# Gate of a second mixture of experts on one 2048-token chunk, with its normalisations inside the last image of the involution, and the last three stages in one program

### What does this kernel compute?

```python
# layer 0: x = x + conv(ln_c(x)); t = t + moe0(ln_t(t))         (not touched)
# layer 1:
def _L1_conv_ref(x, w_v, w1, gn_gamma, gn_beta, w2, b2):       # involution
    t = relu(group_norm(d4_1x1(x, w1), gn_gamma, gn_beta, cmid))
    ...                                                        # wv: a 3 x 3 kernel per pixel, from t
    xv = d4_1x1(x, w_v)
    pats = unfold_patches(xv, 3)
    return (wv * pats).sum(axis=4)                             # nine taps

def _gate(x2, gate_w, gate_b):
    scores = sigmoid(x2 @ gate_w.T)
    s = (scores + gate_b).reshape(T, G, E // G)                # G = 8 groups of 2 experts
    top_groups = top_k(top_k(s, 2)[0].sum(-1), 4)[1]
    ...                                                        # K = 8: both experts of the 4 best groups
    w = w / w.sum(-1, keepdims=True) * 2.5
    return w, idx

def _moe_forward(x2, gate_w, gate_b, w1, w3, w2):
    w, idx = _gate(x2, gate_w, gate_b)
    pos = rank of the token among those that chose its expert
    xb = zeros((E, 256, DIM)).at[flat_e, pos].set(x_rep, mode='drop')
    h = silu(xb @ w1) * (xb @ w3)
    yb = h @ w2
    return (yb.at[flat_e, pos].get(mode='fill', fill_value=0.0) * w).reshape(T, K, DIM).sum(1)

x = x + _L1_conv_ref(_ln_c(x), ...)
t = _to_tokens(x)
t = t + _moe_forward(_ln_t(t), ...)
```

### What was edited?

The gate and the experts become functions that write into the involution's own engine programs, so no block ends between the three stages. The involution's buffers move into parts of the gate's two large arrays that the first 2048 tokens don't use. The normalisations of those tokens (four blocks of 512) are put between the taps of the last image on TensorE and VectorE, and behind its images on ScalarE. The gate takes 2048 tokens at once: one instruction where there were four, the comparison of groups as 14 comparisons of slices without the tie mask, and separate sums (`marks`) of the tokens taken after each 512. VectorE's adding of the last image's own taps moves behind the selection of groups. The gate's and the experts' loads are issued in the midst of the involution; the two later activation table loads go. The unit pairs of the experts keep their code.

```diff
+CB = 4
+CHUNK, CT = CB * BLOCK, CB * BT
+GATE_AT = (3, 4, 6, 7)
+def gate_experts1(nc, env, ctx, a, out, S, sq, rs, y_rows):
+    def route_tensor(pe, n):
+        pe.wait_ge(G["xn_ready"], n * CB + CB + 2)
+        for b in range(CB):
+            ...
+            for s in range(b * BT, b * BT + BT):
+                mm = pe.matmul(logits[:, s * E1:(s + 1) * E1], rows[:, s % BT * P:(s % BT + 1) * P], gate_w[:, :], start=True, stop=True)
+            mm.then_inc(G["logits_ready"], 1)
+        pe.wait_ge(G["cleared"], 4)
+        pe.wait_ge(G["sel_ready"], n + 1)
+        pe.matmul(rank, env.idf[:, :], before(CT), start=True, stop=False)
+        for s in range(CT):
+            if s < CT - 1:
+                pe.matmul(rank[:, s + 1:, :], env.ones16[:, :], sel[:, s:s + 1, :].broadcast_to([P, CT - 1 - s, G1]), start=False, stop=False)
+            pe.matmul(rank[:, s, :], env.ltri[:, :], sel[:, s, :], start=False, stop=(s == CT - 1))
+        pe.matmul(marks, env.idf[:, :], before(CB), start=True, stop=False)
+        for s in range(CT):
+            mm = pe.matmul(marks[:, s // BT:, :], env.ones16[:, :], sel[:, s:s + 1, :].broadcast_to([P, CB - s // BT, G1]),
+                           start=False, stop=(s == CT - 1))
+        mm.then_inc(G["rank_ready"], 1)
+        pe.wait_ge(G["wp_ready"], n + 1)
+        pe.wait_ge(S["summed"], IMAGES * OWN_ADDS)
+        for s in range(CT):
+            mm = pe.matmul(turned[s // BT][:, s % BT * P:(s % BT + 1) * P], parts[:, s, :], env.idb[:, :], start=True, stop=True)
+            ...
+    def normalized(dve, m, q):
+        dve.wait_ge(G["rs_ready"], m + 1)
+        dve.tensor_tensor(block(XN, m), cent[q], half(rs, q), ALU.mult).then_inc(G["xn_ready"], 1)
+        def select(n):
+            ...
+            for g in range(G1):
+                own = lambda k: group[:, :, g:g + 1].broadcast_to([P, CT, k])
+                if g > 0:
+                    dve.tensor_tensor(above[:, :, g, 0:g], group[:, :, 0:g], own(g), ALU.is_ge).then_inc(G["compared"], 1)
+                if g < G1 - 1:
+                    dve.tensor_tensor(above[:, :, g, g + 1:], group[:, :, g + 1:], own(G1 - 1 - g), ALU.is_gt).then_inc(G["compared"], 1)
+            ...
+        select(0)
+        meanwhile()
+        weigh(0)
+        count(0)
+        ...
+        chunks(dve, later)
         # in the involution's programs
@@ sync
             for n in range(FIRST_IMAGES + 2):
                 reload(n, n % 2)
+            tail.sync[0](sp)
...
             sp.wait_ge(S["sent"], 16 * (IMAGES - FIRST_IMAGES))
+            tail.sync[1](sp)
@@ gpsimd
+            tail.gpsimd[0](pool)
...
             pool.tensor_tensor(grid(image(X, last)), grid(image(X, last)), pool_sum[last % 2][:, :, :], ALU.add).then_inc(S["pool_summed"], 1)
+            tail.gpsimd[1](pool)
@@ tensor
+            def last_body(n, q):
+                tap(n, q, 0)
+                pe.wait_ge(S["own_joined"], 16 * FIRST_IMAGES)
+                tap(n, q, 1)
+                tail.center(pe, 0, 0)
+                tail.center(pe, 1, 1)
+                tap(n, q, 2)
+                tail.variance(pe, 0, 0)
+                tap(n, q, 3)
+                tail.variance(pe, 1, 1)
+                tap(n, q, 4)
+                tail.center(pe, 2, 0)
+                tap(n, q, 5)
+                tail.center(pe, 3, 1)
+                tail.variance(pe, 2, 0)
+                tap(n, q, 6)
+                tail.variance(pe, 3, 1)
+                tap(n, q, 7)
+                tap(n, q, 8)
...
             images(pe, body)
+            tail.tensor(pe)
@@ scalar
             images(act, body)
+            for m in range(CB):
+                tail.norm(act, m, m % 2)
+            tail.scalar(act)
@@ vector
+                    if isinstance(n, int) and n == IMAGES - 1 and k in GATE_AT:
+                        tail.normalized(dve, GATE_AT.index(k), GATE_AT.index(k) % 2)
...
-            last = IMAGES - 1
-            dve.wait_ge(S["summed"], IMAGES * OWN_ADDS)
-            dve.tensor_tensor(grid(image(X, last)), grid(image(X, last)), own_sum[last % 2][:, :, :], ALU.add).then_inc(S["summed"], 1)
+            def join_last():
+                last = IMAGES - 1
+                dve.wait_ge(S["summed"], IMAGES * OWN_ADDS)
+                dve.tensor_tensor(grid(image(X, last)), grid(image(X, last)), own_sum[last % 2][:, :, :], ALU.add).then_inc(S["summed"], 1)
+            tail.vector(dve, join_last)
-def phase_gate1(nc, env, a):
...
-                with maybe_loop(engine, r * (FIRST_BLOCKS // 2), end) as i:
-                    for q in range(2):
-                        body(i * 2 + q, q)
...
-def phase_experts1(nc, env, a, out):
...
```

More of the change, by code:

```diff
@@ L51 @@
 BT, BLOCKS = BLOCK // P, TOKENS // BLOCK
[L52 to L55, removed]
+CB = 4
+CHUNK, CT = CB * BLOCK, CB * BT
+CHUNKS = TOKENS // CHUNK
+FIRST_IMAGES = CHUNK // PIX
+STEPS1 = 17
 UNIT1 = BLOCK // 2
+GATE_AT = (3, 4, 6, 7)
 WSCALE = 32.0
@@ L725, in phase_tokens0 @@
         parts = [Y[0:E0, rest0 + (4 + k) * C // 2:rest0 + (5 + k) * C // 2].bitcast(BF16) for k in range(3)]
+        env.row_table = Y[0:1, rest0 + 2 * HALF:rest0 + 2 * HALF + 2 * P].bitcast(I32)
         biasrow = W[:, :].rearrange("p (e n) -> p e n", n=WCOLS)[:, :, 4 * H0:4 * H0 + C].bitcast(BF16)
@@ L1175, in phase_involution, with later_xn, later_wt @@
         sb = lambda n, s, d=F32: ctx.enter_context(nc.sbuf_tensor(f"iv_{n}", s, d))
+        free = [CHUNK, CHUNK]
+        def later_xn(*shape):
+            first, free[0] = free[0], free[0] + shape[0] * shape[1]
+            return env.XN[:, first:free[0]].rearrange("p (a b) -> p a b", b=shape[1])
+        def later_wt(size, dtype):
+            first, free[1] = free[1], free[1] + (size if dtype is F16 else 2 * size)
+            return env.WT[:, first:free[1]].bitcast(dtype)
         wv, w1, gavg = sb("wv", [P, C]), sb("w1", [P, P]), sb("gavg", [P, P])
-        w2, w2b, gn = sb("w2", [P, TAPS, P]), sb("w2b", [P, TAPS]), sb("gn", [P, 2])
-        wa, wb = sb("wa", [P, TAPS, P], F16), sb("wb", [P, TAPS, P], F16)
-        got = [sb(f"got{q}", [P, TPI, C]) for q in range(2)]
+        w2b, gn = sb("w2b", [P, TAPS]), sb("gn", [P, 2])
+        w2 = later_wt(TAPS * P, F32).rearrange("p (k o) -> p k o", k=TAPS)
+        wa, wb = (later_wt(TAPS * P, F16).rearrange("p (k o) -> p k o", k=TAPS) for _ in range(2))
+        got = [later_xn(TPI, C) for q in range(2)]
         sq, rs, y = (sb(n, [P, PIX]) for n in ("sq", "rs", "y"))
[L1181 to L1187, removed]
+        unread = [later_wt(PIX, F16) for k in range(2)]
+        ct = [later_wt(PIX, F16) for q in range(2)]
+        xv = [later_wt(PAD * PAD, F32).rearrange("p (h w) -> p h w", w=PAD) for q in range(2)]
+        pool_part = [later_xn(SIDE, SIDE) for k in range(POOL_TAPS)]
+        pool_sum = [later_xn(SIDE, SIDE) for q in range(2)]
+        own_part = later_xn(SIDE, SIDE)
+        own_sum = [later_xn(SIDE, SIDE) for q in range(2)]
         t = sb("t", [P, 32])
+        tail = gate_experts1(nc, env, ctx, a, out, S, sq, rs, y)
         D = env.psum
@@ L1337, in rows @@
                 center(n, 1)
+            def last_body(n, q):
[17 more added lines that the diff above has]
+                tap(n, q, 8)
             def body(n, q, ahead):
                 first = isinstance(n, int) and n == 0
+                if isinstance(n, int) and n == IMAGES - 1:
+                    last_body(n, q)
+                    return
                 tap(n, q, 0)
@@ L1466, in _ @@
             dve.sem_inc(S["split_ready"], 1)
+            tail.begin(dve)
             dve.sem_inc(S["product_ready"], 2)
@@ L1775, in phase_experts1 @@
-def phase_experts1(nc, env, a, out):
-    X, XN, WT, served = env.X, env.XN, env.WT, env.served
-    with ExitStack() as ctx:
-        names = "up_ready sig_steps mid_ready down_ready x_done sent".split()
-        S = {n: ctx.enter_context(nc.semaphore(f"e1_{n}")) for n in names}
-        sb = lambda n, s, d=F32: ctx.enter_context(nc.sbuf_tensor(f"e1_{n}", s, d))
-        sig, u, h = ([sb(f"{n}{q}", [P, UNIT1]) for q in range(2)] for n in ("sig", "u", "h"))
-        A, B, spread_w, y = ([env.psum[i][:, q * HALF:q * HALF + UNIT1] for q in range(2)] for i in range(4))
-        block = ctx.enter_context(nc.Block())
-        def cols(buf, n, q):
-            return buf[:, bass.ds(n * BLOCK + q * UNIT1, UNIT1)]
-        def group_steps(engine):
-            finals = [engine.value_load(env.finals1[0:1, g:g + 1], min_val=g, max_val=(g + 1) * BLOCKS - 1) for g in range(G1)]
-            return [(finals[g - 1] + 1 if g else 0, finals[g]) for g in range(G1)]
-        @block.sync
-        def _(sp):
-            last = sp.value_load(served[0:1, G1:G1 + 1], min_val=G1, max_val=G1 * BLOCKS)
-            wait_apart(sp, S["x_done"], last * 2 + 2, env.passed)
-            count = sp.value_load(env.sends[0:1, 0:1], min_val=FIRST_IMAGES, max_val=IMAGES)
-            with sp.Fori(0, count) as n:
```

(81 more changed lines are left out.)

443 lines of the change are left out of this document (248 added, 195 removed).

### Where does the old version spend its time?

How to read it: one execution, slowest core, us unless ns; L and a number is a source line. 1 busy time by engine, 2 the same in 40 slices (tenths; PEclk the granted TensorE clock), 3 DMA queues, 4 the chain that set the end, 5 groups by cost and what they waited for, 6 DMA issues and landing times. The chain is left out here.

```text
span 1207.1 us, 34845 instructions
## 1 busy us (share of the span) xinstructions
PE 1042.3 (86%) x9825; PEld 714.2 (59%) x9826; DVE 918.1 (76%) x2170; ACT 787.9 (65%) x2046; POOL 564.6 (47%) x438
## 2 busy tenths in 40 slices
PE   7957698877699999999999999289999999946698
PEld 2322354444599999999999999134344444313464
DVE  5669588787677777777787777159999999964587
ACT  6866499998277777777777777166566666603475
POOL 0024047577366433333333333547898898990000
PEclk9979899998699999999999999699999999975599
DMA  7200033222133111111111111213444544332000
GB/s 223 68 0 0 3 115 102 86 69 64 36 102 96 55 46 47 48 45 40 42 43 39 44 41 40 86 35 70 110 102 118 139 114 110 90 87 90 0 1 36
DMA packets 65069, 80.98 MB, mean 67 GB/s; under 512 B 10505, under 2 KB 51101, under 8 KB 64848
## 3 DMA queue, kind: packets, MB, share of 16 engines
q1 hardware_dynamic: 51696, 46.96, 13.6%
q0 software_dynamic: 13280, 32.73, 10.8%
HBM read 36.60 MB, written 28.88 MB: 54 GB/s over the span
## 5 line engine op out<-in xcount | busy, mean ns | idle before, releaser
L590 ACT ACTIVATE Y<-ps 128x256 f16<-128x256 f32 x584 | 223.7, 383 | 127.2 <-PE ps L544 92.9
L487 POOL DMA_INDIRECT expert_out<-Y x152 | 149.5, 984 | 272.8 <-DVE Y L656 242.1
L636 DVE SCALAR_TENSOR_TENSOR Y<-ps,Y 128x256 f16<-128x256 f32 x584 | 241.4, 422 | 44.6 <-ACT Y L590 36.5
L524 PE MATMUL ps<-Y,weights 128*128 128x128 f16 x1168 | 213.0, 221 | 6.4 <-DVE Y L636 5.8
L528 PE MATMUL ps<-Y,weights 128*128 128x128 f16 x1168 | 212.8, 220 | 0.0
L525 PE MATMUL ps<-Y,weights 128*128 128x128 f16 x1168 | 212.8, 220 | 0.0
L542 PE MATMUL ps<-weights,Y 128*128 128x128 f16 x1160 | 209.9, 219 | 0.0
L543 PE MATMUL ps<-weights,Y 128*128 128x128 f16 x1160 | 209.9, 219 | 0.0
L544 PE MATMUL ps<-weights,Y 128*128 128x128 f16 x1160 | 209.9, 219 | 0.0
L1270 POOL TENSOR_TENSOR iv_pool_sum<-iv_pool_sum,iv_pool_part 128x1024 f32<-128x1024 f32 x80 | 194.0, 2425 | 7.3 <-DVE iv_pool_part L1495 0.7
L1137 POOL DMA_INDIRECT dispatched<-d_rows,slot x128 | 128.4, 1003 | 90.7 <-issue 49.5
(11 more groups left out here) (330 smaller groups left out, 2221.8 us busy)
## 6 DMA issues: line engine op xcount, KB each, us to landing
Y<-dispatched SPq DMA_DIRECT2D x152, 65.5 KB
X<-x SPq DMA_DIRECT2D x16, 512.0 KB, 4.5
iv_got<-expert_out SPq DMA_DIRECT2D x16, 512.0 KB, 4.1
out<-X SPq DMA_DIRECT2D x16, 512.0 KB, 3.0
X<-iv_pool_sum POOLq DMA_DIRECT2D x15, 512.0 KB, 4.5
X<-iv_own_sum POOLq DMA_DIRECT2D x15, 512.0 KB, 4.5
Y<-w_moe SPq DMA_DIRECT2D x8, 512.0 KB
expert_out<-Y POOLq DMA_INDIRECT x152, 2.2
```

The costliest lines, as they stand in the source:

```text
L487: pool.indirect_dma_start(env.yt, bass.IndirectOffsetOnAxis(ap=token[:, k:k + 1], axis=0), result[:, k, :], None, bounds_check=TOKENS - 1, ...
L524: pe.matmul(out, high, xh, start=True, stop=False)
L590: act.activation(hh[e][:, part_cols[h]], hidden[e][h], ACT.Relu).then_inc(hi_ready[e], 1)
L636: dve.scalar_tensor_tensor(hl[e][:, cols], hidden[e][h], 0.0, hh[e][:, cols], ALU.max, ALU.subtract).then_inc(h_split[e], 1)
```

### What were the times without the change?

| what | us |
|---|---|
| median of 3 runs (1209.4 to 1211.41) | 1209.88 |
| the profiled execution's own time | 1208.95 |
| its span in the profile | 1207.1 |

### Faster or slower?

The kernel now needs 2.9% less time.

| | us |
|---|---|
| before, median of 4 runs (1208.9 to 1211.41) | 1209.64 |
| after, median of 4 runs (1172.72 to 1174.4) | 1173.7 |
| ratio | 0.9705, 95% interval 0.9688 to 0.9722 |
| after, span of the profiled execution | 1172.6 |

The change saves 35.9 us; 31 were forecast. The part of the kernel ahead of the last image differs between executions by a few us without any change of code there, so traces are compared here from one event: the end of the last sum of image 14 on VectorE (1061.82 us in the trace before, 1064.18 after). In the table the first three lines are points in time from that event, the others too.

The account below looks back on a forecast made before the run. Serial stages, not one engine, bound the end. Last image 5 us later, then a 27 us gate pass and 6.06 us of register loads put the first expert product at 1113.5 against 1144.3: 31 us less, 1179 us, range 1171 to 1188.

Parts of the forecast that it names:

- The seam: Between the last image's taps and the gate: 13.5 us of waiting for GpSimd's sums at the block end is removed.
- The normalisations: Four leave the gate's chain and share the last image, which comes 5 us later, its taps ending at 1080.5 us.
- Logits: Start of the gate's single pass: four blocks take 7.5 us at the half clock; forecast as 6 us.
- sigmoid input: In the gate's single pass, after the logits: 0.5 us.
- selection: In the gate: reciprocals 2.2 us, 14 small comparisons about 2.8, other wide operations about 4, together 9 us.
- ranks: In the gate, on TensorE: 3 us.
- weights with GpSimd beside them: In the gate: 3 us, with 2 more for GpSimd's last sum and cast running beside VectorE.
- counting and decision: End of the gate: counting, the decision and the register load that skips the rest take 3.5 us.
- GpSimd beside VectorE: In the gate's weights: GpSimd's last sum and cast, running beside VectorE, add 2 us.
- Register loads: Before the first expert product: VectorE's 6.06 us have nothing to do with the block end and stay.
- The strongest way to slower: Last image held up 20 us, wide selection saving nothing; about 1215 us with a low clock into the experts; slower: chance 0.02.

### Why was the prediction right?

The main cause: the end of this kernel is a row of serial stages, and the change shortens the row from the last image to the first expert product by 37.1 us (82.5 to 45.4 us, counted from the end of the image before the last) and leaves the rest as it was (62.8 and 63.0 us). In the medians 35.9 us arrive, 1209.64 to 1173.7 us. The experiments divide it. With the block end put back and the normalisations behind it, the stretch from the same point to the end is 26.6 us longer, so these two make up 26.6 of 36.9 us. The 2048-token width with the rest of the rewriting makes up the other 10.3. How these divide was not tried; splitting selection, ranks and weights of the changed kernel into four passes of 512 tokens cost 12.9 us by itself.

One part of the rest shows in the trace before: the gate prepared a fifth block of 512 tokens that was never needed, and its normalised values stood in VectorE's order ahead of the fourth block's weights. The ranks of the fourth block were done at 1131.16 us, VectorE took them up at 1132.62:

```profile
1132.01 0.69 DVE L1695 TENSOR_TENSOR g_xs<-ps,g_rs 128x512 f32<-128x512 f32 x1 [2.07 <-ACT g_rs L1662]
1132.62 0.18 DVE L1726 SCALAR_TENSOR_TENSOR g_keep<-ps,g_total 128x32 f32<-128x32 f32 x1
```

Point by point:

- The seam. The forecast took 13.5 us of waiting at the block's end as removed. That was right, and it has two parts: GpSimd's sums, which end 10.2 us after VectorE's own sum, and 3.3 us from GpSimd's last instruction to TensorE's first in the next block, a distance that a block end put back alone into the changed kernel repeated (1088.51 to 1091.77 us).
- The normalisations. The forecast put the last image 5 us later; its own sum ended 7.0 us later (20.7 against 13.7 us from the image before), but the logits overlap its end and start at 18.4, where 18.7 was forecast. That the two agree is luck: the last image was 2.0 us longer than forecast, and the overlap of 2.3 us, which the forecast did not have, made up for it. Hiding the normalisations and removing the block end do not add up, since each hides part of the same wait. With the normalisations put back behind the taps alone the end came 9.9 us later, with the block end put back alone 9.1, with both 26.6. Seen from the kernel with both put back, either step alone brings 16.7 or 17.5 us and the two together 26.6. Without a block end, normalisations behind the taps cost two things: the logits started 6.3 us later, and took 3.3 us longer at the half clock.
- Sizes, most of them a little high. Logits 6 us forecast, 3.8 measured from their start to the sigmoid; sigmoid input 0.5, measured 0.5; selection 9, measured 6.4; ranks 3, measured 3.1; weights with GpSimd beside them 5, measured 4.7; counting and decision 3.5, measured 3.1. Together that is 21.5 us where 27 were forecast. These 5.5 us, with 0.3 of the logits' start and 0.6 of the register loads, are the 6.3 by which the first expert product came before its forecast place. The logits' 6 us lay between the 7.5 that the old gate's time gives at the half clock and what full speed gives: TensorE came out of a busy last image at 2.4 GHz, 3.72 us for 32 products. With TensorE idle before them, behind the bare normalisations or behind a block end, the same products took 6.98 us.
- Selection: the reciprocal was taken as four times 0.55 us and took 1.75. The 14 comparisons were put at 2.8 and took 2.0, the other wide operations at 4 and took 2.7. The wide ones with the tie mask, run in their place, took 3.8.
- GpSimd beside VectorE. The 2 us were right: a masked product and a cast took 1.76 and 1.01 us beside GpSimd's addition and cast, and 0.42 and 0.29 us when the addition was held back and the cast put ahead.
- Register loads. The forecast said that 6.06 us before the first expert product are not the block end's and stay; they became 5.44. Moving the loads to where they are needed brought the first product 1.8 us forward, which shows that they held it by that much, and lost 2.7 us in the experts.
- The strongest way to slower, wide matmuls and ScalarE's chain holding the last image up by 20 us, did not come: the last image was held up by 7.0 us and not by 20, and its TensorE clock stayed at 1.00 throughout.

The change left 3.8 us on the table by the traces: with ScalarE's squares in pairs and GpSimd's last addition held until the weights are made, the stretch to the end takes 104.6 us instead of 108.4, and the kernel 1168.3 us, where the changed kernel took 1173.8 beside it. The other 1.7 us of that difference lie ahead of the last image, in code that is the same.

### What carries over to other kernels?

Where the end of a kernel is serial, find what fills the wait at each seam before removing the seam: a block end here cost 3.3 us itself and kept everything behind it waiting through the 10.2 us of GpSimd's sums. Move work from behind the seam between instructions whose engine has room, and look at the order on the helping engine (two squares first: 2.1 us). Batch small instructions before counting elements: from 64 columns, four times as many cost 1.9 times the time in a product, 3.2 times in a reciprocal. Hold back work of GpSimd that nothing waits for until VectorE's chain is done.

### What did the runs show of the hardware that was not expected?

- Keeping TensorE busy with idle products raised the granted clock in the gate from 0.55 to 0.92 and gained nothing: the ranks came 0.46 us earlier, and VectorE's next product spent that waiting beside GpSimd's addition (2.25 us instead of 1.76). Behind 3.70 us of idle TensorE in the register loads the granted clock was 0.68 over the next 5 us.
- The clock's return after the gate came before or after the first expert product without a pattern that the changes explain. Three kernels without idle products had it at 1.00 from the first product and took 61.65 to 61.81 us for the experts; five with 0.50 to 0.55 over the first 5 us took 62.95 to 63.36. But with idle products over the register loads it was 1.00 too, and the experts took 63.02 us. A gain of 1 us ahead of such a point can't be read from the total.
- The same code ahead of the last image differed by up to 4.6 us between executions. In the two traces compared here 1.5 us of it arose in the first 15 us, where TensorE's first variance products took 1.02 us in one and 1.91 us in the other. The granted clock reads 1.00 in both stretches, so the cause is open.
